# Neighbour weights ahead of the gathering, and both plain experts joined tile by tile

## What was changed

The products with Wl are made from the turned h, ahead of the gathering, tile by tile between those with Wr (job "pL"); their results are split into high and low parts, and adj gathers them straight into the tile's bank. The sums, their split and the split copy of h are gone. Weight stages use three slots, and GpSimd's weight splits stand at other places in its order. After the last layer both plain experts follow each x2 tile; ScalarE copies their results out of two banks, the first to h and the second to SBUF rows (`second`), and VectorE joins them there. The softmax runs in two groups, four tiles and one. `center`, the first operation of the normalisation, stands apart in the last layer.

```diff
-    LAYER_STEPS = [("add", 0), ("stats", 0), ("add", 1), ("stats", 1), ("norm", 0), ("add", 2), ("norm", 1),
-                   ("add", 3), ("add", 4), ("hT", 0), ("stats", 2), ("hT", 1), ("stats", 3), ("norm", 2),
-                   ("zR", 0), ("stats", 4), ("norm", 3), ("zR", 1), ("hT", 2), ("norm", 4), ("zR", 2),
-                   ("hT", 3), ("hT", 4)]
-    LAST_STEPS = [("add", 0), ("stats", 0), ("add", 1), ("stats", 1), ("norm", 0), ("add", 2), ("norm", 1),
-                  ("add", 3), ("add", 4), ("stats2", 0), ("stats", 2), ("norm2", 0), ("stats2", 1),
-                  ("x2T", 0), ("norm2", 1), ("norm", 2), ("stats", 3), ("x2T", 1), ("stats2", 2), ("norm2", 2),
-                  ("norm", 3), ("stats", 4), ("x2T", 2), ("stats2", 3), ("norm2", 3), ("norm", 4),
-                  ("x2T", 3), ("stats2", 4), ("norm2", 4), ("x2T", 4)]
-
-
+    LAYER_STEPS = [("add", 0), ("stats", 0), ("norm", 0), ("add", 1), ("stats", 1), ("hT", 0), ("norm", 1),
+                   ("add", 2), ("stats", 2), ("hT", 1), ("norm", 2), ("pL", 0), ("add", 3), ("stats", 3),
+                   ("zR", 0), ("hT", 2), ("norm", 3), ("pL", 1), ("add", 4), ("stats", 4), ("zR", 1),
+                   ("hT", 3), ("norm", 4), ("pL", 2), ("zR", 2), ("hT", 4), ("pL", 3), ("zR", 3),
+                   ("pL", 4), ("zR", 4)]
+    LAST_STEPS = [("add", 0), ("stats", 0), ("center", 0), ("norm", 0), ("add", 1), ("stats", 1),
+                  ("stats2", 0), ("center", 1), ("norm2", 0), ("norm", 1)]
+    for i in range(1, T - 1):
+        LAST_STEPS += [("add", i + 1), ("stats", i + 1), ("x2T", i - 1), ("stats2", i), ("center", i + 1),
+                       ("norm2", i), ("norm", i + 1)]
+    LAST_STEPS += [("x2T", T - 2), ("stats2", T - 1), ("norm2", T - 1)]
...
+        second = [layer_rows[:, 1, n, :] for n in range(3)] + [b_out_row[:, :], out_norm_row[:, :]]
...
             pool.wait_ge(x_again, 16)
-            mixed(0)
-            mixed(1)
-            h_lo(0, 0)
-            h_lo(0, 1)
-            mixed(2)
-            for i in range(2, T):
-                h_lo(0, i)
-            mixed(3)
-            mixed(4)
-            split_stage(stage_l(0))
+            for i in range(T):
+                mixed(i)
+            split_stage(stage_l(1))
             for l in range(1, LAYERS):
+                split_stage(stage_r(l))
                 pool.wait_ge(layer_rows_loaded[l % 2], 48 * (l // 2 + 1))
-                split_stage(stage_r(l))
-                for step, i in LAYER_STEPS:
-                    if step == "norm":
-                        h_lo(l, i)
-                    elif step == "hT":
-                        h_bias(l, i)
-                split_stage(stage_l(l))
+                for i in range(T):
+                    h_bias(l, i)
+                split_stage(stage_l(l + 1))
+            split_stage(PRE + 1)
             pool.wait_ge(pos_hi_ready, 1)
             pool.tensor_tensor(pos_hl[1], pos[:, :, :], pos_hl[0].bitcast(F32), ALU.subtract).then_inc(pos_split, 1)
-            split_stage(PRE)
             for i in range(T):
                 pool.wait_ge(h_ready, T * (LAYERS - 1) + i + 1)
                 pool.tensor_tensor(xm[:, i, :], xm[:, i, :], h[:, i, :], ALU.add).then_inc(x2_ready, 1)
-                if i == 3:
-                    split_stage(PRE + 1)
...
+            def p_hi(l, i):
+                hi_of(("pL", l, i), p_r[0][:, i, :], bank("pL", l, i)[0:TP, :])
...
             def take_first(t):
 
-                act.wait_ge(tile_full, t + 1)
-                act.activation(h[:, t, :], expert_bank(t)[0:TP, :], ACT.Copy).then_inc(first_taken, 1)
+                act.wait_ge(tile_full, 2 * t + 1)
+                act.activation(h[:, t, :], expert_bank(0)[0:TP, :], ACT.Copy).then_inc(first_taken, 1)
+
+            def take_second(t):
+
+                act.wait_ge(tile_full, 2 * t + 2)
+                act.activation(second[t], expert_bank(1)[0:TP, :], ACT.Copy).then_inc(second_taken, 1)
...
             for l in range(LAYERS):
-                for n, (chunks, at) in enumerate(SUMS):
-                    act.wait_ge(sums_full, len(SUMS) * l + n + 1)
-                    act.activation(sum_part(s_c[0], n), sum_psum(n), ACT.Copy).then_inc(sums_hi, 1)
                 last = l == LAYERS - 1
+                split_stage(stage_r(l + 1))
...
-                    if step == "x2T" and i >= 2:
-                        take_first(i - 2)
-                    if (step, i) == ("norm2", 2):
-                        split_stage(PRE + 1)
-                if not last:
-                    split_stage(stage_l(l + 1))
...
+                        if i >= 1:
+                            take_first(i - 1)
+                    if (step, i) == ("pL", 4):
+                        split_stage(stage_l(l + 2))
...
+            def distances(tiles, group):
+                act.wait_ge(x2_sq_ready, tiles[-1] + 1)
+                act.wait_ge(dots_scaled, group)
+                for t in tiles:
+                    ins = act.activation(attn_t[:, t, :], attn_t[:, t, :], ACT.Relu, bias=x2_sq[:, t:t + 1])
+                link(ins)
+                at = slice(tiles[0], tiles[-1] + 1)
+                act.activation(attn_t[:, at, :], attn_t[:, at, :], ACT.Sqrt).then_inc(dist_ready, 1)
+
+            distances(range(T - 1), 1)
+            hi_of_tile(("x2T", T - 1), T - 1, x2_c)
+            take_first(T - 2)
+            act.wait_ge(layer_full, T * LAYERS)
             first_unit_hi(0)
+            take_second(T - 2)
             first_unit_hi(1)
+            distances(range(T - 1, T), 2)
+            act.wait_ge(s_ready, 1)
+            act.activation(s_hl[0][:, :, :, :, 0:TP].rearrange("p s k a n -> p (s k a) n"),
+                           s_f[:, :, :, :, 0:TP].rearrange("p s k a n -> p (s k a) n"),
+                           ACT.Copy).then_inc(s_hi_ready, 1)
+            take_first(T - 1)
...
+            take_second(T - 1)
             for t in range(T):
                 act.wait_ge(attn_ready, t + 1)
                 act.activation(h[:, t, :], h[:, t, :], ACT.Copy, scale=attn_t[:, t, 0:1]).then_inc(first_scaled, 1)
...
+            def p_lo(l, i):
+                lo_of(("pL", l, i), p_r, bank("pL", l, i)[0:TP, :], lambda a: a[:, i, :])
+
             dve.wait_ge(layer_rows_loaded[0], 48)
-            for i in range(3):
+            for i in range(T):
+                p_lo(0, i)
                 root_product(0, i)
+            dve.wait_ge(xm_ready, T)
...
-                for n in range(len(SUMS)):
-                    dve.wait_ge(sums_hi, len(SUMS) * l + n + 1)
-                    minus_hi(sum_part(s_c[1], n), sum_psum(n), sum_part(s_c[0], n)).then_inc(sums_free, 1)
-                for i in range(3, T):
-                    root_product(l, i)
...
             dve.wait_ge(dots_full, 1)
...
+            dots_of(range(T - 1), dots_bank[0:TP, :])
+            dve.wait_ge(dist_ready, 1)
+            shifted(0, T - 1)
+            inverse(0, 2)
+            lo_of_tile(("x2T", T - 1), T - 1, x2_c)
+            inverse(2, T - 1)
+            logits(0, T - 1)
+            unit_lo_of(0, 0)
             dve.wait_ge(bank_full, after("d", 1))
...
+            dots_of(range(T - 1, T), bank("d", 1)[0:TP, 0:EXPERTS])
+            unit_lo_of(1, 0)
+            dve.wait_ge(dist_ready, 2)
+            shifted(T - 1, T)
+            inverse(T - 1, T)
+            logits(T - 1, T)
             s_lo()
             dve.wait_ge(exps_ready, T)
             dve.reciprocal(a_sum[:, :], a_sum[:, :]).then_inc(a_rsum_ready, 1)
-            unit_lo_of(0, 0)
-            unit_lo_of(1, 0)
 
             for t in range(T):
-                dve.wait_ge(tile_full, T + t + 1)
+                dve.wait_ge(second_taken, t + 1)
                 dve.wait_ge(first_scaled, t + 1)
-                dve.scalar_tensor_tensor(out=h[:, t, :], in0=expert_bank(t)[0:TP, :],
-                                         scalar=attn_t[:, t, 1:2], in1=h[:, t, :],
-                                         op0=ALU.mult, op1=ALU.add).then_inc(tile_free, 1)
+                dve.scalar_tensor_tensor(out=h[:, t, :], in0=second[t], scalar=attn_t[:, t, 1:2],
+                                         in1=h[:, t, :], op0=ALU.mult, op1=ALU.add).then_inc(tile_free, 1)
...
-            def sum_source(l, i):
-
-
-                pe.wait_ge(h_split, T * l + i + 1)
...
-                for n, (chunks, at) in enumerate(SUMS):
-                    for c, m in enumerate(chunks):
-                        width = at.stop - at.start
-                        for part in range(2):
-                            ins = pe.matmul(sum_bank(n)[:, c * width:(c + 1) * width], h_r[part][:, i, block_cols(m)],
-                                            adj[0][:, i, at], start=i == 0 and c == 0 and part == 0,
...
+            def neighbour_job(l, i):
+
+                pe.wait_ge(bank_free, after("hT", l, i))
+                tile_product(start_job(("pL", l, i))[0:TP, :], h_c, i, weights(stage_l(l))).then_inc(bank_full, 1)
+
```

(226 more changed lines are left out.)

82 lines of the change are left out of this document (19 added, 63 removed).

## The program it belongs to

```python
for Wl, bl, Wr, g, b in params:                       # three layers
    s = segment_sum(h[src], dst, num_segments=625)
    agg = s / maximum(cnt, 1.0)
    h = residual + agg @ Wl.T + bl + h @ Wr.T
    h = prelu(layer_norm(h, g, b), a_prelu); residual = h
x = x + h + mix(xn)                                    # attention branch
y = layernorm(x)
attn = softmax(scales / (norm(y[:, None] - positions) + 0.1))
out = einsum('btn,btd,nde->bte', attn, y, value_w)     # 128 experts
x = x + out @ out_W.T + out_b
```

## Where the time went without the edit

| | before |
|---|---|
| median of 3 runs | 1935.49 us (1931.99 to 1935.77) |
| the profiled execution | 1933.75 us, span 1931.7 us |
| TensorE busy | 1889.8 us, 98% |
| VectorE busy | 1572.8 us, 81% |
| GpSimd busy | 729.1 us, 38% |
| ScalarE busy | 598.2 us, 31% |
| chain that ended last | TensorE 93%, VectorE 3% |

### Profiler output for the unedited kernel

How to read it: one execution, slowest core, us unless ns; L and a number is a source line. 1 busy time by engine, 2 the same in 40 slices (tenths; PEclk the granted TensorE clock), 3 DMA queues, 4 the chain that set the end, 5 groups by cost and what they waited for, 6 DMA issues and landing times.

```text
span 1931.7 us, 28984 instructions
## 1 busy us (share of the span) xinstructions
PE 1889.8 (98%) x8737; PEld 1526.6 (79%) x8737; DVE 1572.8 (81%) x2062; ACT 598.2 (31%) x700; POOL 729.1 (38%) x331
## 2 busy tenths in 40 slices
PE   6999989999999999999999999999999999999999
PEld 6887777777777777777777777777777777777777
DVE  6665778988888888888888888888888888888886
ACT  5242236232322323232322322323222323232321
POOL 1125444433333333333333333333333333333330
PEclk8999989999999999999999999999999999999999
DMA  4121211222222222222222222222222222222211
GB/s 149 44 58 36 82 44 55 99 82 81 81 82 83 80 87 87 77 86 87 87 87 87 79 84 78 85 78 85 87 84 79 87 87 87 87 86 77 84 57 49
DMA packets 46925, 153.46 MB, mean 79 GB/s; under 512 B 5504, under 2 KB 5629, under 8 KB 46516
## 3 DMA queue, kind: packets, MB, share of 16 engines
q1 hardware_dynamic: 46900, 153.13, 24.1%
HBM read 151.83 MB, written 1.28 MB: 79 GB/s over the span
## 4 chain that ended last, share of the span: by engine, by line
PE 93%; DVE 3%; ACT 1%; DMA 1%; issue 1%; POOL 1%; DVEq 0%; SPq 0%; ACTq 0%
PE psum L1413 30%; PE psum L1412 29%; PE psum L1414 29%; PE psum L1471 2%; PE psum L1626 2%; DMA xm<-x 1%; PE psum L1434 1%; POOL w_lo L593 0%; DVE h L1273 0%; DVE h L1276 0%; DVE bn L1014 0%; DVE h L1024 0%; DVE h L1262 0%; DVE work L1279 0%; DVE h L1330 0%
## 5 line engine op out<-in xcount | busy, mean ns | idle before, releaser
L1360 DVE SCALAR_TENSOR_TENSOR h<-psum,attn,h 125x512 f32<-125x512 f32 x819 | 606.1, 747 | 226.6 <-PE psum L1414 219.5
L1412 PE MATMUL psum<-w_hi,r_hi 128*125 128x512 f32 x1606 | 635.6, 396 | 5.5 <-DVE h L1360 2.8
L1413 PE MATMUL psum<-w_hi,r_lo 128*125 128x512 f32 x1606 | 637.4, 397 | 0.0
L1414 PE MATMUL psum<-w_lo,r_hi 128*125 128x512 f32 x1606 | 636.0, 396 | 0.0
L670 POOL TENSOR_TENSOR t_all<-raw 128x1024 f32<-128x1024 f32 x126 | 305.1, 2421 | 786.6 <-DVE unit_lo L989 664.4
L1412 PEld LDWEIGHTS psum<-w_hi,r_hi 128*125 128x125 f32 x1606 | 299.5, 187 | 84.3 <-DVE h L1360 3.7
L1413 PEld LDWEIGHTS psum<-w_hi,r_lo 128*125 128x125 f32 x1606 | 298.8, 186 | 74.9
L1414 PEld LDWEIGHTS psum<-w_lo,r_hi 128*125 128x125 f32 x1606 | 298.4, 186 | 74.8
L1413 PE MATMUL psum<-unit_hi,r_lo 128*125 128x512 f32 x882 | 347.6, 394 | 0.0
L1412 PE MATMUL psum<-unit_hi,r_hi 128*125 128x512 f32 x882 | 347.2, 394 | 0.0
L1414 PE MATMUL psum<-unit_lo,r_hi 128*125 128x512 f32 x882 | 345.9, 392 | 0.0
(11 more groups left out here) (204 smaller groups left out, 1246.4 us busy)
## 6 DMA issues: line engine op xcount, KB each, us to landing
raw<-L_ffn_value_weight SPq DMA_DIRECT2D x252, 512.0 KB, 3.7
raw<-L_mix_w_qkv SPq DMA_DIRECT2D x3, 1024.0 KB, 9.2
raw<-L_gnn_Wr_t SPq DMA_DIRECT2D x3, 1024.0 KB, 12.8
raw<-L_gnn_Wl_t SPq DMA_DIRECT2D x3, 1024.0 KB, 6.9
raw<-L_ffn_value_weight SPq DMA_DIRECT2D x2, 1024.0 KB, 4.7
xm<-x SPq DMA_DIRECT2D x1, 1250.0 KB
h<-x SPq DMA_DIRECT2D x1, 1120.0 KB
out<-xm SPq DMA_DIRECT2D x5, 224.0 KB
```

The source lines that it names most:

```text
L1360: dve.scalar_tensor_tensor(out=h[:, t, :], in0=bank_at(PAIR_BANK[name])[0:TP, :], scalar=weight(p, kind, t), in1=h[:, t, :], op0=ALU.mult, ...
L1412: pe.matmul(dest, lhs[0], rhs[0], start=start, stop=False, **more)
L1413: pe.matmul(dest, lhs[1], rhs[0], start=False, stop=False, **more)
L1414: return pe.matmul(dest, lhs[0], rhs[1], start=False, stop=stop, **more)
```

## Timing with the edit

Slower: a run takes 0.84% more time than it did.

The changed kernel takes 1949.89 us (median of 4 runs, 1948.56 to 1950.74), against 1934.43 us for the kernel before on the same chip: a ratio of 1.0084, with a 95% interval of 1.0072 to 1.0096. It is 15.5 us slower; the profiled execution has a span of 1946.8 us, 15.1 us over that of before.

A forecast was written before the change was run, and what follows sets the result against it. TensorE, busy for 98% of the span, was taken as the limit. Minus 2.6 (layers), minus 4 (plain experts), plus 6 (first-pair stall), plus about 2 (clock) was given as plus 1.5 us: 1937 us, range 1925 to 1947 us.

The forecast's parts named there:

- only TensorE's idle time between about 150 and 360 us can be won: Whole kernel: large products stay and gathering moves about as many columns as the summing did, so only this idle time counts.
- the layers win 2.6 us: Layers: removing the split of the sums, GpSimd's copy of h and layer 0's start stalls saves about 2.6 us.
- TensorE's waits for a layer's turned tiles: Ahead of each layer's turned tiles: 2.4 us of waits remain, as the first turn still follows add, statistics and normalisation.
- the strongest way to slower: GpSimd's back-to-back weight splits also hold up the centring, and the first-pair stall reaches full length: 1945 us; slower 0.33.
- both plain experts behind each x2 tile save 3 to 5 us: Ahead of the experts: about 7 us of products face VectorE's chain of about 8 us per tile, saving 3 to 5 us.
- the stall at the first pair: First expert pair: joins reading SBUF beside GpSimd's subtractions delay the third unit's split; TensorE stalls 4 to 8 us, before 0.6.
- plus 2 us of clock: TensorE's clock: a term of about 2 us added to the forecast sum.

## Afterwards

### Why the prediction failed

**The main cause of the 15.5 us is two-fold.** About 7 us come from where the weight buffers of the expert pairs lie: with these new places alone, and the waits that guard them, the kernel before took 1941.36 us instead of 1934.19 us, each pair of experts 25.18 us instead of 25.07 us. The rest, 8.3 us by subtraction, is a later entry into the first pair: the changed layers alone cost 3.9 us (1938.13 against 1934.28 us), and GpSimd's subtractions of weight blocks (its block sums), in the way of VectorE's five joins of the second plain expert, cost 2 to 3 us (1946.99 us with the block sums held back, against 1949.89 us, in runs that scatter by up to 4 us; 1943.20 against 1945.22 us with the old places put back in both).

**Step that failed first: "only TensorE's idle time between about 150 and 360 us can be won".** The prediction took the 63 pairs for untouched, because their products were the same and TensorE waited for nothing there. No wait was added, and the granted clock stayed 1.00; yet 1420 us held 6092 recorded products instead of 6120. The change gave the pairs' seven weight buffers other places, and putting them back in the changed kernel brought 25.07 us a pair back. This term was zero in the sum and measured 7 us. With the places put back the changed kernel took 1945.22 us, inside the range up to 1947 us though 8 us over the forecast of 1937 us; with the new places it took 1949.89 us, outside.

**Step that failed: the layers win 2.6 us.** The start stalls of the first layer did go (TensorE was busy for 78.20 us from 140 to 220 us, 76.61 us before). But TensorE's waits for a layer's turned tiles, taken to remain at 2.4 us, grew to 5.9 us, and to 5.8 us with the changed layers alone. In each layer the gathering now comes last, where before the products with the neighbour weights did, and VectorE gets its first tile later. In the last layer TensorE came to its turn of the first x2 tile at 275.4 us in both kernels; but before, four tiles of 12 products, some 11 us at 0.23 us each, lay between the first tile and that point, and now three tiles of 9 products, some 6 us (estimates from the counts and that spacing). VectorE's first addition there began at 269.11 us instead of 264.39 us. On top of this GpSimd's two weight splits stand back to back as a gathering starts. In the middle layer the first centring (the first operation of the normalisation) took 4.39 us beside them, 3.30 us before. In the last layer, as the timeline of the changed kernel shows, it was 4.42 us instead of 0.72 us:

```profile
265.52 9.20 POOL L581 TENSOR_TENSOR w_lo<-raw,w_hi 128x2048 fp32r<-128x2048 f32 x2 [9.78 <-ACT w_hi L696]
...
270.84 4.42 DVE L1239 SCALAR_TENSOR_TENSOR h<-h,mean_var,layer_rows 125x512 f32<-125x512 f32 x1
```

It ended at 275.26 us, 0.5 us behind GpSimd's splits; the next one took 0.72 us. The prediction named this hold-up as the strongest way to slower, but left it out of the sum. Run alone, the layers cost 3.9 us, and these do not hold the last layer's hold-up: with one of the two splits at its old place that centring took 0.72 us. What it cost was not tried by itself.

**Step that failed: both plain experts behind each x2 tile save 3 to 5 us.** TensorE did wait 8.5 us instead of 9.3 us for x2 and its split, and the first pair's products could begin sooner; but VectorE's chain ended its last x2 tile at 311.39 us instead of 304.98 us, and it is this chain that the softmax follows. So the term of 4 us measured 0.8 us in these waits. With the second expert put back behind the distances and joined from PSUM, and nearly all else as changed, the kernel took 1953.27 us instead of 1949.89 us: given the changed layers and the new order of normalisation the interleaving does no harm, but it could not undo what they cost.

**Mechanism right, size off: the stall at the first pair.** It was put at 4 to 8 us against 0.6 us. TensorE waited 2.1 and 7.5 us there, 9.6 us in all, and the reason given was part of it: the five joins of the second plain expert, which now read SBUF, took 8.1 us beside GpSimd's subtractions of weight blocks, and 3.4 us with these held back, which took 3.9 us off the waits. The rest is put down to the late chain ahead of the joins. The Trainium skill's page "SBUF — State Buffer", section "SBUF: two separate sides", says that a VectorE operation with two SBUF inputs and a GpSimd operation that reads SBUF lock a shared pair of ports for a whole instruction. The trace agrees: the fourth join took 2.84 us and ended 0.55 us behind GpSimd's last block sum, and the fifth took 0.74 us.

**Step that failed: plus 2 us of clock.** The drop came: behind the wait of 7.5 us the granted clock was 0.61 from 340 to 350 us, and the next products came 0.43 us apart instead of 0.23 us (the lower of the two levels, 1.2 instead of 2.4 GHz); eleven such steps cost about 2.2 us. But against this the clock from 270 to 330 us was 0.94 instead of 0.89. From 150 to 376 us the products at the lower level cost about 4.9 us in the changed kernel and 4.4 us in the kernel before (estimates from their spacing beyond 0.23 us), so the term came to about 0.5 us.

**What stays open.** How the place of a buffer slows TensorE's products by half a per cent, and which of the seven buffers does it, was not tried. The parts found, 7.2, 3.9 and 2.9 us, make 14.0 of 15.5 us; the last layer's held-up centring (4.42 us instead of 0.72 us) is in none of them, and neither is what the new order of normalisation and the joined experts won or lost. With the places put back and the block sums held back together (1943.20 us) 8.9 us stay, of which the layers explain 3.9 us; up to 2.3 us may be the later filling of the first two weight buffers that this undoing brings itself (putting the places back gained 4.7 instead of 7 us), and some 2.7 us are not accounted for. Part of what stays is clock: in that kernel's profile the products at the lower level cost about 10.4 us (estimated as above), 6.0 us more than in the kernel before. These are differences of medians from runs that scatter by up to 4 us, and the traces are of one execution each.

### What to carry to other kernels

Count what a change moves inside the longest loop, buffers included: 0.11 us in a pass of 25 us came to 7 us here, about as much as the longest wait outside the loop, and no list of waits shows it; compare the period of the loop and the products in a fixed stretch. When one step of a layer is put behind another, ask when the first tile of its result lands, since the engine that takes the tiles in turn hands this delay on to the end. An operand moved from PSUM to SBUF can be held up by GpSimd, as the five joins were, 8.1 us instead of 3.4 us; set this against what the move makes possible. Here the kernel did not get faster with the second expert back behind the distances and joined from PSUM: it took 1953.27 us instead of 1949.89 us.

### What the runs showed of the hardware

TensorE's pace depended on the places of its buffers in SBUF: the same products, on data of the same shapes, took 232.0 ns each on average with one order of the seven weight buffers of a pair and 233.1 ns with another, steadily (25.07 us and 25.18 us a pair, each to within 0.01 us), with no wait recorded and the granted clock at 1.00. This followed the places in both directions, in the kernel before and in the changed one, and in all eight kernels: four with the first four buffers of a pair in the two old weight slots ran at 25.07 us, four with the last four buffers there at 25.18 us.
